# Four slots of token rows and of per-tile expert parameter rows in a mixture-of-experts stage

**Trace summary.** One profiled execution on the slowest core, in us unless ns is written; L12 is line 12 of the kernel. 1 busy time (PEld: TensorE's weight loads), 2 busy tenths in 40 slices (PEclk: granted clock), 3 DMA queues, 4 the chain that ended last, 5 costly groups with the idle time before them and its releaser, 6 DMA issues.

```text
span 913.4 us, 20576 instructions
## 1 busy us (share of the span) xinstructions
PE 776.7 (85%) x5469; PEld 641.0 (70%) x5470; DVE 602.3 (66%) x1885; ACT 440.0 (48%) x1063; POOL 412.8 (45%) x400
## 2 busy tenths in 40 slices
PE   1659988888988899871499999999999999999992
PEld 1536766666767666651388888888888888888881
DVE  6933677777676776756266666666666666666663
ACT  2316444444444545430355555555555555555550
POOL 5203354444444554542135555554455455545444
PEclk9979999999999999995699999999999999999996
DMA  9002222222232322222623333223323322222322
GB/s 321 1 1 58 69 82 82 81 81 81 81 94 79 104 81 87 87 71 70 244 37 47 46 46 46 46 46 46 46 46 46 46 46 46 46 46 46 47 37 23
DMA packets 45499, 62.52 MB, mean 68 GB/s; under 512 B 4448, under 2 KB 34912, under 8 KB 45216
## 3 DMA queue, kind: packets, MB, share of 16 engines
q1 hardware_dynamic: 29984, 42.11, 15.4%
q0 software_dynamic: 14400, 19.02, 12.9%
q10 hardware_dynamic: 1088, 1.07, 0.4%
HBM read 36.58 MB, written 25.60 MB: 68 GB/s over the span
## 4 chain that ended last, share of the span: by engine, by line
PE 58%; DVE 15%; DMA 9%; issue 8%; DVEq 4%; POOL 3%; POOLq 1%; ACT 1%; SPq 1%; ACTq 0%
PE bank L557 17%; PE bank L540 13%; PE bank L382 5%; DMA o<-wlo_x,work 4%; PE bank L394 4%; DVEq L964 3%; DVE work L844 2%; DMA work<-xbuf 2%; PE bank L458 2%; PE bank L439 2%; PE bank L448 2%; PE bank L468 2%; PE bank L514 2%; PE bank L404 2%; PE bank L403 2%
## 5 line engine op out<-in xcount | busy, mean ns | idle before, releaser
L679 ACT ACTIVATE work<-bank,cst 128x256 f32<-128x256 f32 x312 | 152.3, 488 | 184.8 <-PE bank L540 164.1
L557 PE MATMUL bank<-whi,work 128*128 x1248 | 206.8, 273 | 9.3 <-issue 8.2
L540 PE MATMUL bank<-wlo_x,whi 128*128 128x256 bf16 x1248 | 208.2, 274 | 0.0
L1168 POOL DMA_INDIRECT o<-wlo_x,work x78 | 134.1, 1720 | 113.9 <-DVE wlo_x L1064 98.7
L540 PE MATMUL bank<-wlo_x 128*128 128x256 bf16 x624 | 170.9, 274 | 0.0
L557 PE MATMUL bank<-wlo_x,work 128*128 x624 | 170.2, 273 | 0.0
L1035 DVE TENSOR_TENSOR work<-work 128x512 bf16<-128x512 f32 x156 | 105.4, 696 | 80.5 <-ACT work L680 80.5
L680 ACT ACTIVATE work<-bank,cst 128x256 bf16<-128x256 f32 x312 | 153.6, 492 | 0.0
L557 PEld LDWEIGHTS bank<-whi,work 128*128 128x128 bf16 x1248 | 119.1, 98 | 30.4 <-issue 16.5
L540 PEld LDWEIGHTS bank<-wlo_x,whi 128*128 x1248 | 122.9, 98 | 14.7
L1109 POOL TENSOR_TENSOR wlo_x<-work,whi 128x512 f32 (+1 forms) x64 | 74.5, 1164 | 61.7 <-ACT whi L594 61.4
(11 more groups left out here) (189 smaller groups left out, 1229.3 us busy)
## 6 DMA issues: line engine op xcount, KB each, us to landing
work<-wall SPq DMA_DIRECT2D x64, 256.0 KB, 2.7
work<-xbuf SPq DMA_DIRECT2D x39, 260.0 KB, 2.8
wlo_x<-xin SPq DMA_DIRECT2D x4, 1024.0 KB, 11.5
o<-wlo_x SPq DMA_DIRECT2D x16, 256.0 KB, 2.2
work<-ebc SPq DMA_DIRECT2D x1, 3072.0 KB, 12.0
cst<-pack SPq DMA_DIRECT2D x1, 2033.0 KB, 13.5
o<-wlo_x,work POOLq DMA_INDIRECT x78, 4.0
xbuf<-pad ACTq DMA_DIRECT2D x4, 260.0 KB, 4.1
```

The costliest lines, as they stand in the source:

```text
L540: last = pe.matmul(hp, wt[:, col:col + P], xt[q][:, d, :], start=(n == 0), stop=(n == 5))
L557: last = pe.matmul(bank[6 + a][:, 0:N], ht[p][:, c, a * P:(a + 1) * P], wt[:, col:col + N], start=(n == 0), stop=(n == 3 * FC - 1))
L679: act.activation(hf[j % 2][:, c % 2, :], hp, ACT.Gelu, bias=b)
L1168: pool.indirect_dma_start(out=out, out_offset=bass.IndirectOffsetOnAxis(gi[1 - q][:, a, 1:2].bitcast(U32), 0), in_=yo[:, a, :], in_offset= ...
```

**Old kernel.**

| What | Value |
|---|---|
| Median of 3 runs | 915.84 us (914.65 to 917.34) |
| Profiled span | 913.4 us |
| TensorE busy over the span | 776.7 us, 85% |
| VectorE, ScalarE, GpSimd busy | 602.3, 440.0, 412.8 us |
| TensorE busy from 484 to 873 us | 379.39 of 389.00 us, granted clock 1.00 |
| TensorE busy from 461 to 484 us | 22.29 of 23.00 us, granted clock 1.00 |
| TensorE busy from 448 to 461 us | 12.36 of 13.00 us, granted clock 0.86 |
| DMA share of 16 engines from 484 to 873 us | 0.30, 46 GB/s |

**Reference program.**

```python
x_flat = layernorm(t)                        # [4096, 256]
gate_vals, gate_idx = top_k(x_flat @ router_w, 2)
gates = scatter(softmax(gate_vals))          # [4096, 8], two entries of a row are not 0
h   = gelu(x_flat @ w1[e] + b1[e])           # 256 -> 1024, for each expert e
out = h @ w2[e] + b2[e]                      # 1024 -> 256
res = x_flat + out
normed = (res - mean(res)) * rsqrt(var(res) + 1e-6)
y = sum_e gates[:, e] * (normed * gamma[e] + beta[e])
t = t + y
```

**Patch.** There are now four slots (`NB`) of rows and four of parameter rows. The three parameter rows of a tile's expert are loaded for each tile, spread to all partitions. The loads for tile s+3 wait for the output DMAs of tile s-1. GpSimd's addition of b2 no longer waits for output DMAs, the copy of gate and token number (`gi`) is gone, `yo` has two buffers, and the loop over tiles has four tiles in its body in place of two.

```diff
+NB = 4
-        gbb = carve(3 * E * N).rearrange("p (g e n) -> p g e n", g=3, e=E)
+        gb = [carve(3 * N).rearrange("p (g n) -> p g n", g=3) for _ in range(NB)]
-        xrow = [carve(2 * ROW).rearrange("p (a c) -> p a c", a=2) for _ in range(2)]
+        xrow = [carve(2 * ROW).rearrange("p (a c) -> p a c", a=2) for _ in range(NB)]
-        gi = [carve(4).rearrange("p (a c) -> p a c", a=2) for _ in range(2)]
-        yo = wtail[:, 4 * TILE:4 * TILE + 2 * N].rearrange("p (a n) -> p a n", a=2)
+        yo = [wtail[:, 4 * TILE:4 * TILE + 2 * N].rearrange("p (a n) -> p a n", a=2),
+              carve(2 * N).rearrange("p (a n) -> p a n", a=2)]
...
         def tiles(eng, step):
-            step(0, None, 0, 0)
-            step(1, 0, 1, 0)
-            with eng.Fori(1, NT // 2 - 1) as i:
-                step(2 * i, 2 * i - 1, 0, i)
-                step(2 * i + 1, 2 * i, 1, i)
-            for s in range(NT // 2 * 2 - 2, NT):
-                step(s, s - 1, s % 2, s // 2)
-            step(None, NT - 1, NT % 2, NT // 2)
+            for s in range(NB):
+                step(s, s - 1 if s else None, s, 0)
+            with eng.Fori(1, NT // NB) as i:
+                for j in range(NB):
+                    step(NB * i + j, NB * i + j - 1, j, i)
+            for s in range(NT // NB * NB, NT):
+                step(s, s - 1, s % NB, NT // NB)
+            step(None, NT - 1, NT % NB, NT // NB)
...
+            def load_gb(t, j):
+                e = sp.value_load(tab[0:1, bass.ds(t + NT, 1)], min_val=0, max_val=E - 1)
+                rows_e = ebc.rearrange("(g e) n -> g e n", g=3)[:, bass.ds(e, 1), :].rearrange("g e n -> g (e n)")
+                sp.dma_start(gb[j], rows_e.partition_broadcast(P)).then_inc(s_gb[j], 16)
...
-            load_rows(row_0, 0)
-            load_rows(row_1, 1)
+            load_rows(firsts[0], 0)
+            load_rows(firsts[1], 1)
             sp.wait_ge(s_x1s, 16 * B)
-            sp.dma_start(gbb, ebc.rearrange("(g e) n -> g e n", g=3).partition_broadcast(P)).then_inc(s_gbb, 16)
+            load_gb(0, 0)
+            load_rows(firsts[2], 2)
+            load_gb(1, 1)
+            load_rows(firsts[3], 3)
+            load_gb(2, 2)
+            load_gb(3, 3)
-            def tile_step(s, m, q, u):
-                if s is None or beyond(s, NT - 2):
+            def tile_step(s, m, j, u):
+                if m is None or s is None or beyond(s, NT - 3):
                     return
-                sp.wait_ge(s_r0, s + 1)
-                sp.wait_ge(s_mt, s + 1)
-                load_rows(first_row(s + 2), q)
+                sp.wait_ge(s_add, 32 * s)
+                load_rows(first_row(s + 3), (j + 3) % NB)
+                load_gb(s + 3, (j + 3) % NB)
...
@@ TensorE
-                        transpose_rows(p, u + q)
+                        transpose_rows((j + 1) % NB, u + (j + 1) // NB)
...
@@ VectorE
-                    if first(m):
-                        dve.wait_ge(s_gbb, 16)
-                    e = dve.value_load(tab[0:1, bass.ds(m + NT, 1)], min_val=0, max_val=E - 1)
-                    ga, be = (gbb[:, g, bass.ds(e, 1), :].rearrange("p a n -> p (a n)") for g in range(2))
+                    ga, be = gb[o][:, 0, :], gb[o][:, 1, :]
+                    dve.wait_ge(s_gb[o], 16 * (u + (j + NB - 1) // NB))
...
-                    if not first(m):
-                        dve.wait_ge(s_add, 32 * m)
+                    if not first(m, 2):
+                        dve.wait_ge(s_add, 32 * (m - 1))
                     for a in range(2):
-                        last = ts(yo[:, a, :], r[:, a, :], gi[p][:, a, 0:1], None, ALU.mult)
+                        last = ts(yo[p][:, a, :], r[:, a, :], xrow[o][:, a, N:N + 1], None, ALU.mult)
...
@@ GpSimd
-            pool.wait_ge(s_gbb, 16)
...
-                    e = pool.value_load(tab[0:1, bass.ds(s + NT, 1)], min_val=0, max_val=E - 1)
-                    pool.wait_ge(s_row[q], 16 * (u + 1))
+                    pool.wait_ge(s_row[j], 16 * (u + 1))
+                    pool.wait_ge(s_gb[j], 16 * (u + 1))
                     if not first(s, 2):
-                        pool.wait_ge(s_add, 32 * (s - 1))
-                    pool.tensor_tensor(r0[q], xrow[q][:, :, 0:N], gbb[:, 2, bass.ds(e, 1), :].broadcast_to([P, 2, N]),
-                                       ALU.add)
-                    pool.tensor_copy(gi[q], xrow[q][:, :, N:N + 2]).then_inc(s_r0, 1)
+                        pool.wait_ge(s_yo, s - 1)
+                    pool.tensor_tensor(r0[q], xrow[j][:, :, 0:N], gb[j][:, 2:3, :].broadcast_to([P, 2, N]),
+                                       ALU.add).then_inc(s_r0, 1)
```

More of the change, by code:

```diff
@@ L228, in metaformer_kernel @@
         s_cnt, s_tab, s_ncol, s_pads = sem("count_mm"), sem("table"), sem("row_counts"), sem("pads")
-        s_gbb, s_row = sem("expert_rows_in"), [sem(f"xrow_in{q}") for q in range(2)]
+        s_gb, s_row = [sem(f"expert_rows_in{j}") for j in range(NB)], [sem(f"xrow_in{j}") for j in range(NB)]
         s_mt, s_xh, s_xl, s_mm1, s_g, s_lo, s_mm2 = (
@@ L310, in load_rows @@
                 sp.dma_start(xrow[q], xbuf[bass.ds(row, TILE), :].rearrange("(a p) c -> p a c", p=P)).then_inc(s_row[q], 16)
-            row_0, row_1 = first_row(0), first_row(1)
+            def load_gb(t, j):
+                e = sp.value_load(tab[0:1, bass.ds(t + NT, 1)], min_val=0, max_val=E - 1)
+                rows_e = ebc.rearrange("(g e) n -> g e n", g=3)[:, bass.ds(e, 1), :].rearrange("g e n -> g (e n)")
+                sp.dma_start(gb[j], rows_e.partition_broadcast(P)).then_inc(s_gb[j], 16)
+            firsts = [first_row(t) for t in range(NB)]
             sp.wait_ge(s_wlo, 4 * B)
@@ L522, in _, with tile_step @@
             transpose_rows(0, 0)
-            def tile_step(s, m, q, u):
-                p = 1 - q
+            def tile_step(s, m, j, u):
+                q, p = j % 2, 1 - j % 2
                 if s is not None:
@@ L666, in _, with tile_step @@
                 split_x(s, s)
-            def tile_step(s, m, q, u):
+            def tile_step(s, m, j, u):
                 if s is None:
                     return
+                q = j % 2
                 e = act.value_load(tab[0:1, bass.ds(s + NT, 1)], min_val=0, max_val=E - 1)
[L672 to L679, removed]
+                for h in range(FC // 2):
+                    act.wait_ge(s_mm1, FC // 2 * s + h + 1)
+                    if not first(s) or h >= 2:
+                        act.wait_ge(s_lo, FC // 2 * s + h - 1)
+                    for c in (2 * h, 2 * h + 1):
+                        hp, b = bank[h][:, (c % 2) * TILE:(c % 2 + 1) * TILE], b1[:, bass.ds(e * FC + c, 1)]
+                        act.activation(hf[h % 2][:, c % 2, :], hp, ACT.Gelu, bias=b)
                         last = act.activation(hhi[q][:, c, :], hp, ACT.Gelu, bias=b)
@@ L1028, in _, with tile_step @@
                 split_x(s, s)
-            def tile_step(s, m, q, u):
-                p = 1 - q
+            def tile_step(s, m, j, u):
+                q, p, o = j % 2, 1 - j % 2, (j + NB - 1) % NB
                 if s is not None:
-                    for j in range(FC // 2):
-                        dve.wait_ge(s_g, FC // 2 * s + j + 1)
-                        tt(hlo[q][:, 2 * j:2 * j + 2, :], hf[j % 2], hhi[q][:, 2 * j:2 * j + 2, :], ALU.subtract).then_inc(s_lo, 1)
+                    for h in range(FC // 2):
+                        dve.wait_ge(s_g, FC // 2 * s + h + 1)
+                        tt(hlo[q][:, 2 * h:2 * h + 2, :], hf[h % 2], hhi[q][:, 2 * h:2 * h + 2, :], ALU.subtract).then_inc(s_lo, 1)
                     if not first(s) and not beyond(s, NT - 1):
@@ L1167, in tile_step @@
                     for a in range(2):
-                        pool.indirect_dma_start(out=out, out_offset=bass.IndirectOffsetOnAxis(gi[1 - q][:, a, 1:2].bitcast(U32), 0),
-                                                in_=yo[:, a, :], in_offset=None, compute_op=ALU.add).then_inc(s_add, 16)
+                        pool.indirect_dma_start(out=out, out_offset=bass.IndirectOffsetOnAxis(xrow[o][:, a, N + 1:N + 2].bitcast(U32), 0),
+                                                in_=yo[p][:, a, :], in_offset=None, compute_op=ALU.add).then_inc(s_add, 16)
             tiles(pool, tile_step)
```

**Outcome.** The kernel now needs 3.3% more time.

| Kernel | Median, us | Ratio to the kernel before, 95% interval |
|---|---|---|
| before | 915.25 (4 runs) | |
| changed | 945.23 (942.70 to 946.69, 4 runs) | 1.0327 (1.0305 to 1.0349) |

The changed kernel is 30 us slower. The page of the profile shows the engine that changed: VectorE is busy 659.3 us where it was busy 602.3 us, with one instruction fewer, while ScalarE is as it was (440.1 us) and GpSimd lower (406.3 us).

What follows compares the result with a forecast made beforehand. The prediction took TensorE to bound the second stage and summed 1.5 us in the loop, 1.1 at the start and 0.8 in the tail to 3.4: 915.8 - 3.4 = 912.4 us, range 907.5 to 916.8 us.

Steps and rivals of the forecast that it cites:

- 3.4 us of gain: Second stage, start and tail: 1.5 us of row waits in the loop, 1.1 at the start, 0.8 in the tail.
- first step: Second stage: TensorE bounds it, busy 379.39 of 389.00 us from 484 to 873 us, so only idle time and tail can be won.
- the term for the moved addition: Chain to the row load in the loop: addition (1.26 us) and copy (0.08 us) leave it, so 1.5 us of waits go.
- The way to a slower kernel: TensorE's issue time comes from single steps' register work, shows in three tiles of four, 12.3 us for 7.9, ending at 916.8.
- The 1.1 us for the rows of tile 2 at the start: Start of second stage: two waits go, as tile 2's rows no longer wait for all experts' parameters; 1.1 us gained.
- The parameter loads: Added loads, 384 KB per tile, queue behind their tile's rows and should land before the next output DMA starts; given nothing.
- For the tail 0.8 us: Tail: GpSimd's power can start up to 1.4 us earlier, then the variance limits it; 0.8 us gained.
- The 7.9 us of issue time in front of the second product: TensorE idles there for issue only, about 0.4 us in every second tile; the prediction could not size its change.
- the loop's turn: Possible source of TensorE's 7.9 us issue time: the longer loop body halves it and gives 4 us more.
- register work of single steps: Possible source of TensorE's issue time: it shows in three tiles of four, 12.3 for 7.9 us, taking back 4.4 us.
- 1.5 us in the loop: TensorE's wait for rows in the second stage's loop, expected to go entirely.

**Why the prediction of 912.4 us was wrong.**

**The main cause.** The changed kernel took 945.2 us because GpSimd's addition of b2, let go of its wait for the output DMAs, now runs beside VectorE's fourth subtraction of the split of h. Both read two SBUF tensors. The subtraction takes 2.54 in place of 0.69 us. The work of VectorE, ScalarE and GpSimd forms a ring, in which each waits for the one before it, and that ring then needs 12.1 us for a tile (GpSimd begins the output DMAs of two successive tiles at 695.18 and 707.31 us). This is more than the 10.92 us that TensorE works for a tile, so TensorE no longer sets the time. This is shown from four sides. With that wait alone put back the kernel took 902.0 us. With the addition at the same place but 16 columns wide it took 901.9 us. With an unused addition of 448 columns at that place in the kernel before, that kernel went from 915.95 to 945.0 us, and the same subtraction took 2.42 us. With the parameter loads left out the changed kernel stayed at 946.8 us.

**How 1.85 us a tile became 43 us.** With the wait put back TensorE runs without a gap: a tile costs 5.24 + 5.24 + 0.44 = 10.92 us, two products and four transposes. The collision makes it 12.13 us, so 1.21 us a tile, and 36 tiles make 43.6 us, near the measured 43.2. The other 0.64 us of the 1.85 are, by subtraction, slack of VectorE; with the wait put back VectorE idles in front of the residual additions for TensorE's result, 12.1 us in 27 waits between 484 and 861 us, and in the changed kernel not at all. The first product is what waits, 37.5 us in 36 waits, for the split of the next rows that stands behind the held subtraction.

**Point by point.** The prediction added up 3.4 us of gain from TensorE's waits for rows and from the tail. Its first step, that TensorE bounds the second stage, fitted the kernel before, 379.39 of 389.00 us busy, and was false of the changed one. The step that failed is the term for the moved addition: the sum counted its 1.26 us as taken out of the chain to the row load and put its cost at the new place at nothing, without a reason. That cost was 1.85 us in VectorE's subtraction and 1.21 us of time for each tile. The 1.26 us were the addition's length beside PSUM reads and statistics, and beside the subtraction it took 1.85 us itself. The way to a slower kernel that the prediction did allow for, register work in each step and 916.8 us, is not what happened: that idle time fell to 0.8 us. The Trainium skill, "SBUF — State Buffer", section "SBUF: two separate sides", says that VectorE and GpSimd share one SBUF port pair, and that a VectorE operation with two SBUF inputs contends for it with a GpSimd operation that reads SBUF. The trace agrees: 0.69 against 2.54 us with two SBUF inputs, and 0.42 us for the residual addition with one input in PSUM.

The 1.1 us for the rows of tile 2 at the start went as forecast: of TensorE's waits for rows only one, the first, of 14.3 us, is left. The parameter loads were given nothing, and in the changed kernel they cost nothing that can be measured (946.8 without them, 945.2 with them). For the tail 0.8 us was forecast. In the traces GpSimd's power for the last tile but one began 891.88 - 890.42 = 1.46 us behind the end of VectorE's statistics before and 922.03 - 921.64 = 0.39 us behind it after, so 1.07 us sooner; what of this reached the end of the kernel was not measured by itself.

The 7.9 us of issue time in front of the second product were read wrongly. The prediction tied them to the loop's turn or to register work of single steps. The body of four tiles alone, in the kernel before, gave 914.0 us (ratio 0.999, 0.9975 to 1.0005) and left 7.4 us of them. The traces tie them to rows that arrive just as TensorE reaches the transposes, and the second product behind such transposes is slower as well (5.41 to 5.43 in place of 5.24 us for 48 matmuls). With the addition back behind the DMAs and out of the row load's chain, 0.3 us of them were left between 484 and 861 us and TensorE was busy 375.6 of 377.0 us. With the row load put behind the addition again, 9.4 us of issue and 9.2 us of waits for rows came back, at 935.0 us. So the gain of earlier rows was forecast as 1.5 us in the loop, and up to 14 us came of it and the rest of the change once the collision was out of the way.

The prediction read the chain to the row load by the 1.5 us that TensorE was seen to wait, and did not ask how long the chain is. In the kernel before it goes round once in two tiles, from transposes through the output DMAs, the addition and the row load back to transposes, and took 23.01 us where TensorE works 2 x 10.92 = 21.84 us. Without the addition and the copy it is an estimated 23.01 - 1.26 - 0.08 = 21.67 us, if the landing stays the same. That is just under TensorE's own work, and agrees with the idle time ending there. With the addition put back into that chain alone the kernel took 935.0 us, so the direction is shown. The size is not a clean test, as the output DMAs landed in 5.4 us there, against 4.0 us in the kernel before, and that lengthens the same round; why they landed later stays open.

**The account.** With the collision away, the change gives 14 us against the kernel before; with it, it loses 43 us more: -14 + 43 = +29, measured +30. The two are not independent. The unused addition in the kernel before, whose rows still came late, cost 29 us and led to the same 945.0 us. Where the ring of VectorE, ScalarE and GpSimd sets the length of a tile, earlier rows give nothing. The first stage, whose code is the same, ended between 441.4 and 445.6 us in the profiled executions, so differences of under 4 us between profiled spans carry no reading here.

**What to carry to other kernels.**

Before an operation of GpSimd is freed from a wait, look up in the timeline what VectorE does at the place to which it will move. Where elementwise operations of two SBUF inputs meet on the two engines, they cost more than their rows say, and a wait that looks useless can be what keeps the two apart. The pair to aim at is the one found here: rows loaded straight behind the DMA that frees their slot, and the addition kept where VectorE reads PSUM. If an engine shows issue time behind a DMA wait in many rounds, add up the whole round of waits that leads back to that DMA, compare it with the engine's own work, and test an earlier load before blaming the loop.

**What the runs showed of the hardware.**

- The collision costs more than the two operations in a row. The subtraction alone is 0.69 us and the addition alone 1.26 us, 1.95 together; side by side they took from 698.24 to 700.78 us, 2.54 us, and both were longer. The subtraction ran 0.13 us before the addition began and 0.56 us after it ended at 700.22 us, together its own 0.69 us, so by these rows it made no headway while the addition ran. The Trainium skill, "SBUF — State Buffer", section "SBUF: two separate sides", says that whichever of the two starts first gets the shared ports for the whole instruction and the other is blocked. That the addition was 0.59 us longer, about what the subtraction had left, agrees with it. That the subtraction, which started first, was held for the addition's whole 1.85 us does not, unless the recorded starts on GpSimd, which are rough, are off by more than 0.13 us.
- With 16 columns on GpSimd only GpSimd was held: VectorE kept its 0.69 us and GpSimd's addition took 0.81 us, 0.60 us more than its shortest of 0.21 us.
- An operation with one SBUF tensor as input can be held too. VectorE's addition of a constant to two columns of variances (L1053, changed kernel L1063) takes 0.17 us. In the kernel before it can stand beside GpSimd's addition, and then it ends when that does, after up to 1.24 us:

```profile
890.44 1.26 POOL L1157 TENSOR_TENSOR work<-work 128x512 f32<-128x512 f32 x1 [2.47 <-DMA o<-wlo_x,work]
890.49 1.24 DVE L1053 TENSOR_SCALAR work<-work 128x2 f32<-128x2 f32 x1
896.91 0.17 DVE L1053 TENSOR_SCALAR work<-work 128x2 f32<-128x2 f32 x1
```

- The output DMAs' landing time, as a median from 484 to 861 us, differed between kernels: 3.9 to 4.0 us in the kernel before and in the changed one, with or without parameter loads; 4.3 to 4.5 us in the two kernels of 902 us, with the addition behind the DMAs or narrow at its new place; 5.4 us with the row loads put behind the addition. What sets it is not shown.
